# Key products of a linear attention in three passes of rounded parts instead of fp32

## The diff under test

Keys and queries are each split into a rounded part (fp32r, written by ScalarE) and a rest (GpSimd subtracts), kept beside each other in `kqH` and `kqL`. A block of keys then meets keys and queries in one moving operand, in three passes: rounded x rounded, rounded x rest, rest x rounded. The two banks now hold the first and the second block of keys, not keys and queries. VectorE's two products per call become four, and `m16` waits for all of them.

```diff
--- before.py
+++ after.py
@@ -894,6 +894,7 @@
         norm = sb("qk_norm", [P, 8])
         rr = sb("qk_rnorm", [P, 8])
         kn = sb("k_unit", [P, 512])
+        kqH, kqL = sb("kq_high", [P, 2, 512], F32R), sb("kq_low", [P, 2, 512], F32R)
         aspread = sb("decays_spread", [P, 4, 256])
         nbs = sb("neg_beta_cols", [P, 2, 4])
         seed = sb("decay_seeds", [P, 4, 384])
@@ -923,7 +924,7 @@
 
         decays = Decays(ctx, nc, c, XT, w_ab, ab_rows, bank, sq, nbeta, NT, scratch)
         names = ("kqv_loaded taps_loaded0 taps_loaded1 z_loaded out_loaded out_high out_low y_high y_low kqv_high kqv_low z_high z_low cols proj conv_scaled conv_step conv_done silu_done "
-                 "spread scanned sq_done ss_done norm_done rnorm rk_cast k_unit v_turned v_kept kk_done mp_done m16_done "
+                 "spread scanned sq_done ss_done norm_done rnorm rk_cast k_unit k_high k_low q_high q_low v_turned v_kept kk_done mp_done m16_done "
                  "seeded minus_i z_done zs_done y_ready y_masked xt_ready x_kept t_kept w0a w0a_kept r1 r1_kept c1 "
                  "w1_kept v2 v2_kept v2_rounded w0b w0b_kept r2 r2_kept c2 w2_kept o_done y_raw o_sq y_scaled gain_step gain_in gain_pow "
                  "gain_done y_turned yT_kept out_done added q_step q_fac").split()
@@ -1043,6 +1044,14 @@
                 o = 4 * which
                 g.tensor_tensor(rr[:, o:o + 4], norm[:, o:o + 4], c["mhalf"][:, 0:4], ALU.pow).then_inc(s["rnorm"], 1)
 
+            def q_low(m):
+                pool.wait_ge(s["q_high"], m + 1)
+                g.tensor_tensor(kqL[:, 1, :], cv[:, Q, :], kqH[:, 1, :], ALU.subtract).then_inc(s["q_low"], 1)
+
+            def k_low(m):
+                pool.wait_ge(s["k_high"], m + 1)
+                g.tensor_tensor(kqL[:, 0, :], kn[:, :], kqH[:, 0, :], ALU.subtract).then_inc(s["k_low"], 1)
+
             def wo_low(o):
                 pool.wait_ge(s["out_high"], o + 1)
                 g.tensor_tensor(woL[:, :, :], wo[:, :, :], woH[:, :, :], ALU.subtract).then_inc(s["out_low"], 1)
@@ -1072,7 +1081,7 @@
 
             def m16(m):
 
-                pool.wait_ge(s["mp_done"], m * 4 + 3)
+                pool.wait_ge(s["mp_done"], m * 8 + 8)
                 if m:
 
                     pool.wait_ge(s["y_ready"], m * LEVELS)
@@ -1087,6 +1096,8 @@
                     square(0, which)
                 for which in range(2):
                     rnorm(0, which)
+                q_low(0)
+                k_low(0)
                 m16(0)
                 kqv_low(1)
 
@@ -1100,7 +1111,9 @@
                 output(scale_rows)
                 ahead(rnorm, 0)
                 later(kqv_low)
+                ahead(q_low)
                 output(wo_low)
+                ahead(k_low)
                 output(y_low)
                 ahead(m16)
                 now(z_low)
@@ -1164,6 +1177,16 @@
             def norm_of(m, which):
                 act.wait_ge(s["ss_done"], m * 2 + which + 1)
                 a.activation(norm[:, 4 * which:4 * which + 4], bank[:, PB[which], 0:4], ACT.Identity, bias=c["eps6"][:, 0:1]).then_inc(s["norm_done"], 1)
+
+            def q_high(m):
+                act.wait_ge(s["silu_done"], m * 4 + Q + 1)
+                if m:
+                    act.wait_ge(s["kk_done"], m * 2)
+                a.activation(kqH[:, 1, :], cv[:, Q, :], ACT.Copy).then_inc(s["q_high"], 1)
+
+            def k_high(m):
+                act.wait_ge(s["k_unit"], m + 1)
+                a.activation(kqH[:, 0, :], kn[:, :], ACT.Copy).then_inc(s["k_high"], 1)
 
             def keep_v(m, half):
                 act.wait_ge(s["v_turned"], m * 2 + half + 1)
@@ -1243,8 +1266,10 @@
                 silu(0, Q)
                 for which in range(2):
                     norm_of(0, which)
+                q_high(0)
                 silu(0, V0)
                 silu(0, V1)
+                k_high(0)
                 for half in range(2):
                     keep_v(0, half)
                 kqv_high(1)
@@ -1261,6 +1286,7 @@
                 ahead(scale_out, V0)
                 ahead(silu, Q)
                 later(kqv_high)
+                ahead(q_high)
                 ahead(scale_out, V1)
                 solving(round_v)
                 now(keep_x, 2)
@@ -1277,6 +1303,7 @@
                 now(z_high)
                 now(keep_t, 4)
                 now(keep_x, 4)
+                ahead(k_high)
                 solving(keep_o, 0)
                 output(y_high)
                 now(keep_x, 5)
@@ -1337,9 +1364,11 @@
                     dve.wait_ge(s["scanned"], m * 4 + 4)
                     if m >= 3:
                         dve.wait_ge(s["o_done"], (m - 2) * 2)
-                for part in range(2):
-                    v.tensor_tensor(MP2[:, m % 3, 2 * b:2 * b + 2, part, :], bank[:, PB[K + part], 0:384].unsqueeze(1).to_broadcast([P, 2, 384]),
-                                    D[:, 2 * b:2 * b + 2, :], ALU.mult).then_inc(s["mp_done"], 1)
+                for at, lo, width in ((K, 0, 256), (Q, 256, P)):
+                    for j in range(2):
+                        rows = MP2[:, m % 3, 2 * b + j, :, lo:lo + width]
+                        by = D[:, 2 * b + j, lo:lo + width].unsqueeze(1).to_broadcast([P, 2, width])
+                        v.tensor_tensor(rows, bank[:, PB[at], 0:2 * width].rearrange("p (part t) -> p part t", part=2), by, ALU.mult).then_inc(s["mp_done"], 1)
 
             def factors(h):
                 return fq[:, h % 2, :, :, :].rearrange("p t b j -> p (t b j)")
@@ -1509,7 +1538,7 @@
                     pe.wait_ge(s["kqv_low"], m + 1)
                 if ct in (K, Q) and m:
 
-                    pe.wait_ge(s["mp_done"], m * 4)
+                    pe.wait_ge(s["mp_done"], m * 8)
                 elif m:
 
                     pe.wait_ge(s["v_kept"], m * 2 - (1 if ct == V0 else 0))
@@ -1546,15 +1575,20 @@
 
             def keys(m, b):
                 if b == 0:
-                    pe.wait_ge(s["k_unit"], m + 1)
+                    pe.wait_ge(s["k_high"], m + 1)
+                    pe.wait_ge(s["q_high"], m + 1)
                     pe.wait_ge(s["norm_done"], m * 2 + 2)
-                    pe.wait_ge(s["silu_done"], m * 4 + Q + 1)
                 else:
-                    pe.wait_ge(s["mp_done"], m * 4 + 2)
+                    pe.wait_ge(s["mp_done"], m * 8 + 4)
                 o = b * 256
-                for r, rhs in ((0, kn[:, :]), (1, cv[:, Q, :])):
-                    t.matmul(bank[:, PB[K + r], 0:256], kn[:, o:o + P], rhs[:, o:o + 256], start=True, stop=True)
-                    last = t.matmul(bank[:, PB[K + r], 256:384], kn[:, o + P:o + 256], rhs[:, o + P:o + 256], start=True, stop=True)
+                for at, lo in ((K, 0), (Q, P)):
+                    n = 2 * (256 - lo)
+                    for k, (lhs, rhs) in enumerate(((kqH, kqH), (kqH, kqL), (kqL, kqH))):
+                        if k == 1 and b == 0 and lo == 0:
+                            pe.wait_ge(s["q_low"], m + 1)
+                            pe.wait_ge(s["k_low"], m + 1)
+                        last = t.matmul(bank[:, PB[at], 0:n].rearrange("p (part t) -> p part t", part=2), lhs[:, 0, o + lo:o + lo + P],
+                                        rhs[:, :, o + lo:o + 256], start=k == 0, stop=k == 2)
                 last.then_inc(s["kk_done"], 1)
 
             def y_turn(h, j):
```

## What the kernel has to compute

```python
q = _l2norm(q) * scale
k = _l2norm(k)
g = -jnp.exp(A_log) * jax.nn.softplus(a + dt_bias)
beta = jax.nn.sigmoid(b)
def step(state, xs):
    q_t, k_t, v_t, g_t, beta_t = xs
    state = state * jnp.exp(g_t)[..., None, None]
    kv_mem = jnp.einsum('bhvk,bhk->bhv', state, k_t)
    delta = (v_t - kv_mem) * beta_t[..., None]
    state = state + jnp.einsum('bhk,bhv->bhvk', k_t, delta)
    o_t = jnp.einsum('bhvk,bhk->bhv', state, q_t)
    return (state, o_t)
```

## The kernel as it stood

| | before |
|---|---|
| measured, median of 3 (lowest to highest) | 798.44 us (789.13 to 803.9) |
| the profiled execution's own time | 793.32 us |
| its span on the slowest core | 791.6 us |
| TensorE matmul busy | 696.7 us, 88% |
| VectorE busy | 583.8 us, 74% |
| ScalarE busy | 457.5 us, 58% |
| GpSimd busy | 364.1 us, 46% |
| in 145 to 640 us (linear attention): TensorE, VectorE, ScalarE, GpSimd | 470.3, 428.8, 336.6, 264.1 us |
| granted TensorE clock in 145 to 640 us | 0.96 |

### Its profile

How to read it: one execution, slowest core, us unless ns; L and a number is a source line. 1 busy time by engine, 2 the same in 40 slices (tenths; PEclk the granted TensorE clock), 3 DMA queues, 4 the chain that set the end, 5 groups by cost and what they waited for, 6 DMA issues and landing times. The chain is left out here.

```text
span 791.6 us, 16297 instructions; the slowest of 8 cores (780.2 to 791.6 us)
## 1 busy us (share of the span) xinstructions
PE 696.7 (88%) x6305; PEld 601.7 (76%) x6305; DVE 583.8 (74%) x1084; ACT 457.5 (58%) x1026; POOL 364.1 (46%) x360
## 2 busy tenths in 40 slices
PE   6995956579899999999999999999999988749996
PEld 4763845467788888888888888888888877637885
DVE  2683456487898989889898898898988964355554
ACT  2443426156777676767767677677676766415441
POOL 1332502234374564745647456564565552235540
PEclk9997966579999999999999999999999999968998
DMA  8600002415315042140321303202021000560000
GB/s 258 217 1 1 1 0 17 68 41 68 34 50 81 2 81 25 58 82 2 82 32 51 82 2 81 68 15 82 2 81 42 15 27 14 92 82 1 1 1 27
DMA packets 23260, 38.90 MB, mean 49 GB/s; under 512 B 4816, under 2 KB 11024, under 8 KB 22416
## 3 DMA queue, kind: packets, MB, share of 16 engines
q1 hardware_dynamic: 23184, 37.86, 22.8%
HBM read 37.26 MB, written 0.59 MB: 48 GB/s over the span
## 5 line engine op out<-in xcount | busy, mean ns | idle before, releaser
L1318 DVE SCALAR_TENSOR_TENSOR conv_out<-delta_banks,taps_head,conv_out 128x510 f32<-128x510 f32 (+2 forms) x192 | 140.8, 740 | 7.1 <-ACT conv_out L1132 5.1
L1395 DVE TENSOR_TENSOR y<-delta_banks,c_level 128x512 f16<-128x512 f32 x112 | 77.4, 691 | 38.8 <-PE delta_banks L1608 38.4
L1341 DVE TENSOR_TENSOR delta_matrices<-delta_banks,decay 128x768 f32<-128x768 f32 x64 | 58.3, 953 | 22.5 <-PE delta_banks L1557 21.3
L1052 POOL TENSOR_TENSOR y_cols_low<-XT,y_cols_high 128x1024 fp32r<-128x1024 f32 x14 | 33.2, 2369 | 81.3 <-ACT y_cols_high L1158 81.3
L1223 ACT ACTIVATE x<-delta_banks 128x512 f16<-128x512 f32 x80 | 47.6, 595 | 28.0 <-PE delta_banks L1624 28.0
L1326 DVE TENSOR_TENSOR_SCAN decay<-decays_spread,decay_seeds 128x256 f32<-128x256 f32 x64 | 60.7, 948 | 3.9 <-DMA decays_spread<-decay_scratch 3.9
L1132 ACT ACTIVATE conv_out<-delta_banks,taps_head 128x512 f32<-128x512 f32 x64 | 43.6, 683 | 29.0 <-PE delta_banks L1518 29.0
L1518 PE MATMUL delta_banks<-XT_high,w_kqv_high 128*128 128x512 f32 x128 | 56.1, 439 | 1.7 <-POOL w_kqv_low L1025 1.7
L1623 PEld LDWEIGHTS delta_banks<-y,t 128*128 128x128 f16 x640 | 44.5, 102 | 17.0 <-issue 9.5
L1623 PE MATMUL delta_banks<-y,t 128*128 128x64 f16 x640 | 51.7, 198 | 4.1 <-DVE y L1395 2.9
L1228 ACT ACTIVATE t<-delta_banks 128x512 f16<-128x512 f32 x80 | 48.1, 602 | 11.5 <-PE delta_banks L1624 11.5
(11 more groups left out here) (221 smaller groups left out, 2252.2 us busy)
## 6 DMA issues: line engine op xcount, KB each, us to landing
w_kqv_head<-in_w_in SPq DMA_DIRECT2D x16, 512.0 KB, 8.8
decays_spread<-decay_scratch SPq DMA_DIRECT2D x16, 512.0 KB, 7.5
w_z_head<-in_w_in SPq DMA_DIRECT2D x16, 256.0 KB, 4.0
w_out_head<-in_w_out SPq DMA_DIRECT2D x16, 256.0 KB, 6.7
up_words<-in_pg SPq DMA_DIRECT2D x1, 1024.0 KB, 9.0
up_words<-in_pu SPq DMA_DIRECT2D x1, 1024.0 KB, 11.1
up_words<-in_pd SPq DMA_DIRECT2D x1, 1024.0 KB, 13.9
delta_matrices<-in_sg SPq DMA_DIRECT2D x8, 128.0 KB, 5.0
```

The source lines that it names most:

```text
L1318: v.scalar_tensor_tensor(acc[:, :, lag:256], raw[:, :, 0:256 - lag], cw[:, m % 2, ct, 3 - lag:4 - lag], acc[:, :, lag:256], ALU.mult, ALU. ...
L1341: v.tensor_tensor(MP2[:, m % 3, 2 * b:2 * b + 2, part, :], bank[:, PB[K + part], 0:384].unsqueeze(1).to_broadcast([P, 2, 384]), D[:, 2 * b ...
L1395: v.tensor_tensor(Y16[:, lv, :, :].rearrange("p g (b two s) -> p g b two s", two=2, s=1 << lv)[:, :, :, 0, :], bank[:, YB, :].rearrange("p ...
```

## On the chip

Change in run time: +2.8%.

The changed kernel takes 819.8 us (median of 5 runs); before, 798.44 us. The ratio is 1.0284, with a 95% interval of 1.0242 to 1.0326: slower by 2.8%, where 795 us, a small gain, was forecast. The ratio leaves out one run of each kernel (847.1 us before, 854.67 us after) that took 4 to 6% longer than the others of its kernel.

The account below looks back on a forecast made before the run. TensorE was taken to bound the linear attention, VectorE a close second. From 798.44 us, about 6 us given back in 16 heads less 3 us at the front gave 3 us, so 795 us, range 785 to 805 us.

Parts of the forecast that it names:

- The two casts on ScalarE and two subtractions on GpSimd fall mostly into idle time: In every head: the added casts and subtractions mostly cost nothing, except about 3 us once ahead of the first head.
- VectorE sets the time around the key products: At a head's second key call: the first call's gain turns into waiting, leaving 0.1 to 0.2 us a head.
- its two extra starts: VectorE's products per key call: two of 768 elements become four, same elements, about 0.15 us more a call.
- The gain of TensorE: Key products on TensorE: a call falls from 1.33 to 1.06 us, 0.27 us less, 8.7 us in 16 heads.
- 16 heads were to give back 6 us in the likeliest case: Sum over 16 heads: 0.15 to 0.5 us each gives back 2.5 to 8 us, about 6 likeliest.
- The f16 matrix `m`: GpSimd builds it after all four products: starts about 1.1 us later, ends near 448.8 us, before its reader at 449.38.
- The casts and subtractions ahead of the first head: Before the first head, where nothing covers them: about 3 us once.
- The way to slower that was named: Late key rests and `m`: TensorE waits 1 to 1.5 us a head, clock falls, 818 us; slower by over 2%: 0.06.

## Afterwards

### Why the prediction was wrong

The kernel took 819.8 us where 795 us was forecast, against 798.44 us before. The main cause: the change puts two subtractions per head on GpSimd, and these hold VectorE's decay scans (the instructions that build up the decays over time, with both inputs in SBUF). VectorE runs them ahead of its multiplications of the key products by the decays, and TensorE's second set of key products waits for these. The scans grew from 82.7 to 105.9 us over 15 steps, 23.2 us, and these steps grew by 23.5 us. With the two casts and the two subtractions added alone to the kernel before, and no matmul waiting for them, the kernel took 820.85 us, as long as with the whole change (819.8 us). With the change whole but the subtractions done for one head only it took 797.41 us, and with fills that read nothing in their place 796.93 us, against 798.26 us of the kernel before in the same runs.

- "The two casts on ScalarE and two subtractions on GpSimd fall mostly into idle time": this is the step that failed. Beyond the first head the subtractions were put at nothing. That GpSimd has idle time is true (46% busy before) and was taken as if it settled the matter. They fell into the gap in which VectorE's scans had been running undisturbed: a short scan went from 0.40 to 1.44 us, a long one from 0.68 to 1.26 us, 1.6 us in that head. The trace before had the warning: one and the same scan of 256 elements took 0.68 us in the median and up to 1.79 us, and 1.54 us where GpSimd's subtraction of the projection weights ran. The Trainium skill states the rule, in the page "SBUF — State Buffer", section "Who interferes with whom": a VectorE instruction with two inputs in SBUF contends with a GpSimd instruction that reads SBUF, and not with one that only writes it, and the order of issue decides which of the two is blocked. The trace agrees: the long scan that began 0.57 us into the subtraction for the keys ended 0.55 us behind its end. The run with fills agrees too: beside fills the scans took their usual 0.39 and 0.68 us.

- That VectorE sets the time around the key products, so that the time gained in a head's first set of key products (there are two, one for each sequence) turns into waiting: the runs bear it out. With the subtractions left out of the later heads, TensorE waited 0.29 us for VectorE behind the first set and 0.21 us ahead of the second, and a usual step took 32.40 us against 32.50 us before: 0.1 us gained, the lower end of the 0.1 to 0.2 us that was forecast for such a head. That reading should have led to asking what else could lengthen VectorE; only its two extra starts were counted (0.15 us for each set forecast, 0.13 measured).

- The gain of TensorE was put at 0.27 us for each set of key products. The second set took 1.15 us instead of 1.33 us, 0.18 us less: its first pass takes 0.34 us from start to start, not 0.235 us. In the sum, 16 heads were to give back 6 us in the likeliest case. That is 0.4 us a head, above the 0.1 us of the usual step just given, and so it was too high; with the subtractions left out of the later heads the whole kernel is 0.1% faster than before, with an interval that holds zero.

- The f16 matrix `m`, with which GpSimd begins the next inverse, was said to start 1.1 us later and still to come ahead of its reader. It started 3.74 us behind the start of the second set of key products instead of 2.72 us, 1.0 us later, and was ready 0.5 us ahead of the reader. This step held.

- The casts and subtractions ahead of the first head were to cost 3 us once. On the slowest cores the first read of `m` came at 155.66 us instead of 155.33 us, but these are two different cores. The median of all eight is 155.5 us instead of 152.7 us, 2.8 us later, with the cores of the kernel before spread from 148.5 to 155.3 us. So the term fits, as far as one trace of each kernel can tell.

- The way to slower that was named, a late rest of the keys and an `m` behind its reader for 818 us, gave nearly the measured number by the wrong mechanism. TensorE's wait for the rest of the keys is there, 14 times and 5.0 us in all, but no run shows the time shorter for its absence alone: in the kernel before plus subtractions it does not exist, and the loss is the same. So most likely it hides behind VectorE's delay.

What stays open: how much the wait for the rest of the keys would cost once the scans are free, since both runs that freed the scans shortened or removed that wait as well. With the subtraction for the queries left out of the later heads and that for the keys kept, the kernel took 815.27 us: on the slowest core, in four of the 15 steps, other subtractions of GpSimd met the scans instead. How to foresee that for a core was not worked out. Putting the subtractions on another engine, or where no scan runs, was not tried.

### What to carry to other kernels

An engine's idle share tells whether it has room, not whether its neighbour has. Before work goes into GpSimd's gaps, look what VectorE does in the same microseconds: an instruction of VectorE with two SBUF inputs (a scan, a product of two SBUF tiles) that starts behind a reading instruction of GpSimd is held until that one ends. The sign in a profile is one line of VectorE whose durations differ while its shape does not, and it is booked as busy time, not as a wait.

### What the runs showed of the hardware

- A held scan ends about 0.55 us behind the GpSimd instruction that holds it, for 256 elements (588.95 to 589.50 us), where an undisturbed one takes 0.68 us in all; one of 128 elements ends 0.28 us behind (583.44 to 583.72 us), where an undisturbed one takes 0.39 us. So most of its work is done after the hold. GpSimd is held in turn: the subtraction for the queries, issued while a held scan had just got its turn, lasted 1.68 us, that for the keys, of the same shape, 1.28 us.
- A small instruction is held as well: in the trace before, one and the same product of two SBUF tiles of 8 elements (`o_gain`) took 0.16 us at the least and 0.63 us in the median, and 0.63 us beside GpSimd's squares (456.62 to 457.25 us; the squares ended at 457.23 us). The products of a PSUM bank with the decays, which read one SBUF tile, were not: two of them took 1.82 us both while GpSimd's `y_cols_low` ran (from 441.77 us) and with GpSimd idle when they began (from 445.26 us).
- A GpSimd fill of 1024 elements (0.95 us) beside a scan changed neither the short scan (0.39 us) nor the long one (0.68 us).
- The kernel before already pays. Its scans take 82.7 us in 60 pairs; at 0.68 + 0.39 us a pair would be 64.2 us. By this estimate some 18 us of VectorE's time in those steps on the slowest core are holds by the older subtractions, and its own steps differ for it: 32.5 us as a rule, 34.0 us from 250.25 to 284.25 us, where the subtraction of the output weights came 1.5 us later and met a long scan.
